# The causal mask of the row maxima: from a masked reduction on VectorE to a mask product on TensorE

### Which function is being tuned?

```python
def attention(x, ...):                      # the second layer
    ...
    scores = jnp.einsum('bqhd,bkhd->bhqk', q, k) * scale
    causal = jnp.tril(jnp.ones((s, s), dtype=bool))
    scores = jnp.where(causal[None, None], scores, jnp.finfo(scores.dtype).min)
    probs = jax.nn.softmax(scores, axis=-1)
    out = jnp.einsum('bhqk,bkhd->bqhd', probs, v).reshape(b, s, H)
    return out @ o_w
...
h = x + attention(rmsnorm(x, ln1_w), ...)
out = h + moe(rmsnorm(h, ln2_w), ...)
```

### Which lines change?

In the causal layer, `scores` now adds the diagonal tile's mask to the scores by a second matmul into the same PSUM bank (`mask` as the weights, the identity moving, 128 columns), and `maximum` takes a plain `tensor_reduce` over the same columns in both layers. The fused operation that added the `causal` table, wrote the sum back to PSUM and accumulated the minimum is gone, and the table with its two GpSimd operations. The room that it had goes to `ones`, `rope` and `rwt`, which no longer share or end a later region; `ones` is set at the start by GpSimd, so that VectorE's late `memset` and its semaphore go.

```diff
@@ -267,17 +267,18 @@
 
         small = Strip(SMALL_AT)
         ident, identr = small("ident", [P, P]), small("identr", [P, P], F32R)
-        below = small("below", [P, P])
-        causal = small("causal", [P, S])
+        ones, below = small("ones", [P, P]), small("below", [P, P])
         vcol = small("vcol", [P, 38])
         logits = small("logits", [P, B * NT, NE])
         mask = small("mask", [P, P], F32R)
+        rope = small("rope", [P, 2, NT, RD])
         modall = small("modall", [P, B, 2 * NC])
         gqk = small("gqk", [P, 1])
         sst, rst = small("sst", [P, NT]), small("rst", [P, 2, NT])
         sst2, rst2 = small("sst2", [P, NT]), small("rst2", [P, 2, NT])
         rsh = small("rsh", [P, 2, NT * 2 * H])
         nmax, rden = small("nmax", [P, 2, 2 * NT]), small("rden", [P, 2, NT, 2])
+        rwt = small("rwt", [P, NC, NE])
         rwh, rwl = small("rwh", [P, NC, NE], F32R), small("rwl", [P, NC, NE], F32R)
         rb = small("rb", [P, NE])
         row_of = small("row_of_slot", [P, NROUTED], I32)
@@ -330,10 +331,8 @@
         xh, xl = rest("xh", [P, NC, S], F32R), rest("xl", [P, NC, S], F32R)
         junk = rest("junk", [P, S])
         ssh = rest("ssh", [P, NT, 2 * H])
-        rope = rest("rope", [P, 2, NT, RD])
-        rwt = yt[:, 0, 0:NC * NE].rearrange("p (c e) -> p c e", e=NE)
         vrow = junk[:, 0:P]
-        wemb = at("w_emb", rest.where - 4 * (2 * NT * RD + NT * 2 * H + S + 2 * NC * S), [P, NC, 2 * D])
+        wemb = at("w_emb", rest.where - 4 * (NT * 2 * H + S + 2 * NC * S), [P, NC, 2 * D])
 
 
         last_ = Strip(WEIGHTS_AT)
@@ -361,7 +360,6 @@
         slot = work("slot", [P, 2, B * NT])
         slot_i, part_i = work("slot_int", [P, 2, B * NT], I32), work("part_int", [P, 2, 2, B * NT], I32)
         part = work("part", [P, 2, 2, B * NT])
-        ones = work("ones", [P, P])
         upto, tok1 = work("upto", [P, P]), work("token_plus_1", [P, B * NT])
         ef, rf, rtmp = work("expert_f", [P, NROUTED]), work("row_f", [P, NROUTED]), work("row_tmp", [P, NROUTED])
         assert work.where <= last_.where - ew_size * (2 * NR - 1)
@@ -370,7 +368,6 @@
 
         v_ld, v2_ld = sem("vectors_loaded"), sem("small_tables_loaded")
         c_ok, r_ok, m_ok = sem("constants_ready"), sem("rounded_constants_ready"), sem("vals_and_stack_set")
-        ones_ok = sem("ones_set")
         step = sem("dve_steps")
         vT, wemb_ld, mod_mm = sem("vectors_turned"), sem("w_emb_loaded"), sem("modulation_product")
         rw_ok, rw_hi, rw_lo = (sem(f"router_weights_{x}") for x in ("scaled", "hi", "lo"))
@@ -424,7 +421,7 @@
         def step_chunk(n):
             return STEP_EXPERTS + (n + 1) * NT
 
-        CONSTANTS, MEMORY = 9, 4
+        CONSTANTS, MEMORY = 8, 4
 
         def before(key, kind):
 
@@ -781,7 +778,6 @@
                         pe.wait_ge(h_n, NT * (j - B + 1))
                     turn(key, lambda t: res[:, t, c * P:(c + 1) * P])
                 elif kind == "upto":
-                    pe.wait_ge(ones_ok, 1)
                     ring.wait_free(pe, key)
                     bank = ring.bank(key)
                     nc.tensor.matmul(psum[:, bank, 0:P], ones[:, :], below[:, :], start=True, stop=True)
@@ -807,10 +803,15 @@
                 if M % STEPS_P == 0:
                     wait_stack(pe, M // STEPS_P)
                 sq.wait_free(pe, M)
-                n = (t + 1) * P if phase(k) == 2 else S
+                causal = phase(k) == 2
+                n = (t + 1) * P if causal else S
+                bank = sq.bank(M)
                 st = stack[0:XSTACK, :, h % NSTK]
-                sq.filled(nc.tensor.matmul(psum[:, sq.bank(M), 0:n], st[:, 0, t * P:(t + 1) * P], st[:, 1, 0:n],
-                                           start=True, stop=True), M)
+                last = nc.tensor.matmul(psum[:, bank, 0:n], st[:, 0, t * P:(t + 1) * P], st[:, 1, 0:n],
+                                        start=True, stop=not causal)
+                if causal:
+                    last = nc.tensor.matmul(psum[:, bank, t * P:n], mask[:, :], identr[:, :], start=False, stop=True)
+                sq.filled(last, M)
 
             def turn_max(p):
 
@@ -826,13 +827,13 @@
                     p = M // STEPS_P
                     pe.wait_ge(rows_ld[p % 2], 16 * (p // 2 + 1))
                 sk.wait_free(pe, M)
-                masked = phase(k) == 2
-                lo = t * P if masked else 0
+                causal = phase(k) == 2
+                lo = t * P if causal else 0
                 bank = sk.bank(M)
                 st = stack[0:XSTACK + 1, :, h % NSTK]
                 last = nc.tensor.matmul(psum[:, bank, lo:S], st[:, 1, t * P:(t + 1) * P], st[:, 0, lo:S],
-                                        start=True, stop=not masked)
-                if masked:
+                                        start=True, stop=not causal)
+                if causal:
                     last = nc.tensor.matmul(psum[:, bank, lo:lo + P], identr[:, :], mask[:, :], start=False, stop=True)
                 sk.filled(last, M)
 
@@ -1211,7 +1212,7 @@
         def _(pool):
             nc.gpsimd.memset(ident[:, :], 0.0).then_inc(c_ok, 1)
             nc.gpsimd.memset(vs[:, :, 0:P], 0.0).then_inc(c_ok, 1)
-            nc.gpsimd.memset(causal[:, :], 0.0).then_inc(c_ok, 1)
+            nc.gpsimd.memset(ones[:, :], 1.0).then_inc(c_ok, 1)
             nc.gpsimd.memset(below[:, :], 1.0).then_inc(c_ok, 1)
             pool.wait_ge(c_ok, 4)
             nc.gpsimd.affine_select(out=ident[:, :], in_=ident[:, :], compare_op=ALU.not_equal, fill=1.0, base=0,
@@ -1219,8 +1220,6 @@
 
             nc.gpsimd.affine_select(out=vs[:, 0, 0:P], in_=vs[:, 0, 0:P], compare_op=ALU.is_ge, fill=NEG, base=0,
                                     pattern=[[1, P]], channel_multiplier=-1).then_inc(c_ok, 1)
-            nc.gpsimd.affine_select(out=causal[:, S - P:], in_=causal[:, S - P:], compare_op=ALU.is_ge, fill=NEG, base=0,
-                                    pattern=[[-1, P]], channel_multiplier=1).then_inc(c_ok, 1)
 
             nc.gpsimd.affine_select(out=below[:, :], in_=below[:, :], compare_op=ALU.is_ge, fill=0.0, base=-1,
                                     pattern=[[1, P]], channel_multiplier=-1).then_inc(c_ok, 1)
@@ -1547,14 +1546,10 @@
             def maximum(M):
                 k, h, t = head_step(M)
                 sq.wait_full(dve, M)
+                n = (t + 1) * P if phase(k) == 2 else S
                 c = h % 2 * NT + t
-                out = nmax[:, M // STEPS_P % 2, c:c + 1]
-                if phase(k) == 1:
-                    sq.cleared(V.tensor_reduce(out, psum[:, sq.bank(M), :], AX.X, ALU.max, negate=True), M)
-                else:
-                    x = psum[:, sq.bank(M), 0:(t + 1) * P]
-                    sq.cleared(V.tensor_tensor_reduce(out=x, in0=x, in1=causal[:, (NT - 1 - t) * P:], scale=-1.0, scalar=-NEG,
-                                                      op0=ALU.add, op1=ALU.min, accum_out=out), M)
+                sq.cleared(V.tensor_reduce(nmax[:, M // STEPS_P % 2, c:c + 1], psum[:, sq.bank(M), 0:n], AX.X, ALU.max,
+                                           negate=True), M)
 
             for n in range(2):
                 V.memset(vals[n][:, :, :, :], 1.0).then_inc(m_ok, 1)
@@ -1600,9 +1595,6 @@
                                 V.tensor_scalar(w, w, vcol[:, 28 + n:29 + n], None, ALU.mult).then_inc(w2_sc, 1)
                         elif key[0] not in ("wo1", "wo2", "ws"):
                             beside(key)
-                    if k == LAST and m == 1:
-                        ring.wait_full(dve, ("v", LAST, NT - 1))
-                        V.memset(ones[:, :], 1.0).then_inc(ones_ok, 1)
 
             def lo_of_x(i):
                 dve.wait_ge(x_hi, i + 1)
```

### What does the profiler show before the change?

How to read it: one execution, slowest core, us unless ns; L and a number is a source line. 1 busy time by engine, 2 the same in 40 slices (tenths; PEclk the granted TensorE clock), 3 DMA queues, 4 the chain that set the end, 5 groups by cost and what they waited for, 6 DMA issues and landing times.

```text
span 1354.3 us, 18762 instructions
## 1 busy us (share of the span) xinstructions
PE 1186.5 (88%) x6091; PEld 834.9 (62%) x6091; DVE 754.5 (56%) x1833; ACT 563.4 (42%) x1232; POOL 291.7 (22%) x243
## 2 busy tenths in 40 slices
PE   4857989999999889999989889989898798999970
PEld 4734645665566446557667667656666677888860
DVE  4346377467545765566565666475625765444432
ACT  3215355445443555555454544444445432222210
POOL 2312222201210021001012101100133432555530
PEclk9968989999999999999999989999998999999995
DMA  6055333224312631343464444265368633556569
GB/s 235 1 182 186 109 116 126 84 63 156 110 47 75 209 119 48 136 156 84 140 206 132 147 157 128 75 211 157 102 234 282 207 102 101 109 110 110 111 125 332
DMA packets 92415, 186.82 MB, mean 138 GB/s; under 512 B 12800, under 2 KB 23456, under 8 KB 90784
## 3 DMA queue, kind: packets, MB, share of 16 engines
q1 hardware_dynamic: 83808, 165.68, 37.9%
q0 software_dynamic: 8512, 19.93, 7.9%
HBM read 115.84 MB, written 69.47 MB: 137 GB/s over the span
## 4 chain that ended last, share of the span: by engine, by line
PE 72%; DVE 10%; DMA 6%; ACT 5%; issue 4%; SPq 1%; POOL 1%; ACTq 0%; DVEq 0%; POOLq 0%
PE psum L849 13%; PE psum L670 9%; PE psum L672 7%; PE psum L671 7%; PE psum L833 6%; PE psum L812 6%; PE psum L679 3%; PE psum L925 3%; PE psum L927 3%; PE psum L926 3%; PE psum L952 2%; PE psum L954 2%; PE psum L953 2%; PE psum L759 1%; PE psum L895 1%
## 5 line engine op out<-in xcount | busy, mean ns | idle before, releaser
L1140 ACT ACTIVATE probs<-psum 128x512 f32<-128x512 f32 (+3 forms) x512 | 254.8, 516 | 233.6 <-PE psum L836 117.3
L833 PE MATMUL psum<-stack 97*128 97x512 f32 (+3 forms) x512 | 196.4, 384 | 30.4 <-ACT probs L1140 19.5
L1553 DVE TENSOR_REDUCE nmax<-psum 128x1 f32<-128x512 f32 x256 | 170.6, 685 | 90.9 <-PE psum L812 86.7
L812 PE MATMUL psum<-stack 96*128 96x512 f32 (+3 forms) x512 | 210.3, 416 | 7.1 <-DMA stack<-split_s 6.5
L849 PE MATMUL psum<-probs,vals 128*33 128x512 f32 (+3 forms) x1024 | 212.6, 538 | 0.0
L1556 DVE CUSTOM_DVE_ANT_0 psum<-psum,causal 128x128 f32<-128x128 f32 (+3 forms) x256 | 123.2, 503 | 18.7 <-PE psum L812 18.1
L833 PEld LDWEIGHTS psum<-stack 97*128 97x128 f32 x512 | 99.3, 194 | 54.1 <-ACT probs L1140 30.4
L812 PEld LDWEIGHTS psum<-stack 96*128 96x128 f32 x512 | 100.2, 196 | 41.6 <-issue 28.5
L849 PEld LDWEIGHTS psum<-probs,vals 128*33 128x33 f32 x1024 | 50.3, 113 | 101.8 <-issue 69.6
L670 PE MATMUL psum<-w_hi,xh 128*128 128x512 f32 (+1 forms) x256 | 95.3, 372 | 7.3 <-POOL xl L1233 5.6
L671 PE MATMUL psum<-w_hi,xl 128*128 128x512 f32 (+1 forms) x256 | 93.8, 367 | 0.0
(11 more groups left out here) (235 smaller groups left out, 2358.9 us busy)
## 6 DMA issues: line engine op xcount, KB each, us to landing
stack<-split_s SPq DMA_DIRECT2D x384, 128.0 KB, 3.1
split_s<-split SPq DMA_DIRECT2D x64, 512.0 KB, 2.8
xt<-in_x_dram SPq DMA_DIRECT2D x4, 1024.0 KB, 5.7
x_s<-yt SPq DMA_DIRECT2D x4, 1024.0 KB, 5.0
xt<-x_s SPq DMA_DIRECT2D x4, 1024.0 KB, 5.1
yt<-in_x_dram SPq DMA_DIRECT2D x4, 1024.0 KB, 5.6
res<-x_s SPq DMA_DIRECT2D x4, 1024.0 KB, 7.8
acc_s<-yt SPq DMA_DIRECT2D x4, 1024.0 KB, 5.9
```

The source lines that it names most:

```text
L812: sq.filled(nc.tensor.matmul(psum[:, sq.bank(M), 0:n], st[:, 0, t * P:(t + 1) * P], st[:, 1, 0:n], start=True, stop=True), M)
L833: last = nc.tensor.matmul(psum[:, bank, lo:S], st[:, 1, t * P:(t + 1) * P], st[:, 0, lo:S], start=True, stop=not masked)
L1140: sk.cleared(nc.scalar.activation(probs[:, M % NX, lo:S], psum[:, sk.bank(M), lo:S], ACT.Exp, scale=SCALE), M)
L1553: sq.cleared(V.tensor_reduce(out, psum[:, sq.bank(M), :], AX.X, ALU.max, negate=True), M)
```

### What were the times without the change?

| | |
|---|---|
| time, median of 3 runs (lowest to highest) | 1354.78 us (1354.19 to 1356.03) |
| the profiled execution: its own time, and its span | 1356.03 us, 1354.3 us |
| TensorE busy, matmuls | 1186.5 us (88%) |
| VectorE busy | 754.5 us (56%) |
| ScalarE busy | 563.4 us (42%) |
| chain that ended last | PE 72%, DVE 10%, DMA 6%, ACT 5% |
| TensorE idle from 600 to 980 us until a VectorE result, all lines | 26.1 us |
| TensorE idle from 600 to 980 us until a ScalarE result | 4.4 us |

### Faster or slower?

Run time went up by 1.0%.

| | before | after |
|---|---|---|
| time, median (lowest to highest) | 1354.49 us (1352.37 to 1356.03) | 1369.9 us (1363.52 to 1371.3) |
| ratio, 95% interval | | 1.0102 (1.007 to 1.0134) |
| profiled execution: own time, span, mean granted clock of TensorE | 1356.03, 1354.3 us, 0.957 | 1359.9, 1358.2 us, 0.965 |
| TensorE busy | 1186.5 us | 1200.5 us |
| VectorE busy | 754.5 us | 742.7 us |

The change made the kernel slower by 1.0%. The profiled execution of after is 10 us faster than the median of after: of the six executions with a recorded clock it had the highest mean (0.965 and 1359.9 us; the others 0.961 and 1363.52, 0.960 and 1366.21, 0.958 and 1368.76, 0.957 and 1371.3, 0.955 and 1371.05). The median and the range of after in the table are those of four executions, without the two at 1359.9 and 1366.21 us; over all six the median is 1367.5 us.

A forecast was written before the change was run, and what follows sets the result against it. The prediction took TensorE to bound the second attention stage: 1354.8 us, plus 23 us for 256 added matmuls, minus 7 us of waits for VectorE, gave 1371 us, range 1358 to 1385 us.

The forecast's parts named there:

- TensorE is the bound: Second attention stage: TensorE sets the pace, busy 203.0 of the 220 us from 640 to 860, against 130.6 for VectorE.
- no slack: TensorE in the second attention stage: it has no spare time there for the 256 added matmuls of 128 columns.
- strongest way to the other side: Matmul almost hidden (0.05 us, 13 us in all), most of 26 us waits removed: about 1347 us; faster by over 0.2%: 0.13.
- 0.09 us a matmul: Added mask matmuls on TensorE: estimated 0.09 us each, 23 us for 256, bounds 15 and 38 us.
- what VectorE gives up: VectorE's maxima: 848 ns of masked reduction and accumulator read become 685 ns, freeing about 0.16 us a step, some 40 us.
- the 7 us given back: TensorE's waits for VectorE from 600 to 980 us sum to 26.1 us; a quarter goes, 7 us.
- the prediction's premise: Second attention stage: scores run fourteen steps ahead of their use, hiding VectorE's speed at one maximum.
- the moved tables: Moved tables and sooner GpSimd set-up: worth under 1 us, as they lie beside loads.

### Why was the prediction right in its result, and where its steps missed?

The forecast was 1371 us, slower, by a sum of +23 us for 256 more matmuls and -7 us for a lighter VectorE. The kernel took 1369.9 us, ratio 1.0102 (1.007 to 1.0134).

**The main cause.** The slowdown is the 256 extra mask matmuls on TensorE, the engine that sets the pace of the causal attention. With them alone, and VectorE's masked reduction left as it was, the kernel took 1368.58 us against 1354.74 us, the whole of the loss. The stage of the causal attention, with the time lost at the half clock taken off, grew from 388.3 us to 402.5 us with the matmuls alone and to 401.1 us with the full change.

**Right: TensorE is the bound, and the matmul doesn't hide among its neighbours.** At the full clock a step with no wait in it got longer by 0.11 to 0.12 us at each width of the scores; one of 512 columns went from 0.53 us to 0.65 us. What the prediction had as "no slack" was wrong, though: TensorE stood idle for 33.2 us of this stage, and the matmuls took up 8 us of that. So the net price of a matmul, 0.055 us, is near the 0.05 us of the prediction's strongest way to the other side; the kernel didn't get faster by it, since the lighter VectorE, which was to remove most of TensorE's waits, took only 1.9 us off them by itself (33.2 to 31.3 us).

**Wrong size: 0.09 us a matmul.** The prediction read the price of such a matmul as the distance from its start to the next start, 0.07 to 0.15 us, and took 0.09, which is 23 us for 256. On the engine it is 0.11 us, 28 us in all, since the new matmul delays the one after it as well: the next scores matmul takes 0.28 us to its successor where it took 0.23. It was read from the old mask matmul of the transposed scores, in front of four transposes that one row sums up and in front of the value products, where this half of the price isn't seen. It isn't a price of columns: with 32 moving columns instead of 128 the kernel took 1367.92 us, and a step of 512 columns 0.64 us at the shortest in both. What stays the same between the two is the load of the next weights, which starts when the short matmul starts and has only that matmul to hide behind. That this load is what costs the 0.11 us is argued and not shown: it fits the steps, but no run varied the load by itself. The Trainium skill (TensorE: Matmul & The Clock Gate, "LDWEIGHTS (loading the stationary operand)") gives the nanoseconds of a load as its columns divided by 1.2, whatever the rows, an estimate of 107 ns for 128 columns; the traces agree with it in the 0.11 us of one matmul and the 0.105 us of each further one. They don't agree for every load of 128 columns: four transposes of 97 moving columns in the kernel before load 128 columns each, and their starts lie only 0.08 us apart (0.50 us for the four, 0.25 us for one; their load records are 0.14 us long, those of the mask 0.19 us):

```profile
719.21 0.50 PE L759 MATMUL psum<-ident,o_pair 97*128 97x97 f32 x4
...
719.49 0.42 PE L812 MATMUL psum<-stack 96*128 96x384 f32 x1
```

**Wrong: what VectorE gives up.** The prediction added the masked reduction's 706 ns and its accumulator read's 142 ns to 848 ns, and had 40 us freed by a plain reduction of 685 ns. The read starts together with the next operation and mostly overlaps it: three maxima in a row took 1.63 us before and 1.55 us after. VectorE's busy time fell by 11.8 us in all, from 754.5 us to 742.7 us, not by 40.

**Right in size, wrong in its cause: the 7 us given back.** The prediction let a quarter of TensorE's waits for VectorE go by the relief of VectorE. The waits of TensorE in the stage did fall, from 33.2 to 24.4 us. But they fell to 25.3 us with the matmuls alone, when VectorE did all that it did before. TensorE's own longer steps filled waits that it had anyway: it came later to results that had been late. So of 22 us more busy time in the stage, 14 came out as time (busy and idle together 355.1 + 33.2 before, 377.2 + 25.3 with the matmuls alone). The plain reduction alone took the kernel to 1349.2 us, ratio 0.9968 (0.994 to 0.9996), and only 1.4 us of that is in the stage at the full clock. Much of the rest looks like the clock: TensorE ran at half of it for 10.2 us of the stage against 20.5 before, and the two profiled spans times their mean granted clocks, an estimate of the time at the full clock, are 1347.4 x 0.961 = 1295 us and 1354.3 x 0.957 = 1296 us. Why the clock differed stays open. This fits the prediction's premise that the scores, 14 steps ahead, hide VectorE's speed at a maximum. On top of the matmul the reduction brought nothing that the times can show: 1368.42 us with both, 1368.58 us with the matmul alone; in the stage at the full clock it is 1 to 2 us (402.5 us with the matmul alone, 400.5 and 401.1 us with both).

**Not contradicted: the moved tables are worth under 1 us.** With the matmul and the reduction but every table and the set-up in their old places the ratio was 1.0087 (1.0059 to 1.0115), the same as the full change's 1.0102 within an uncertainty of about 4 us, which is too wide for the 1 us itself.

That the sum came out so near is luck: its two errors have opposite signs, a gross price too low by 5 us (23 against 28), and 7 us more absorbed than was subtracted (28 gross against 14 net). Of the 14 us that didn't come out, 8 are waits that fell; the other 6 never show as busy time of the stage, which rose by 22 us and not by 28. The 28 is the price of an undisturbed step times 256, but 15 of the new matmuls run ahead of the stage and others beside a wait; how the 6 us split stays open. How far the waits absorb isn't a fixed share either: with the mask matmul made three times over the kernel took 1407.44 us, so that the first 256 cost 0.055 us each and the 512 further ones 0.075 us, always under the 0.105 to 0.12 us that TensorE spends on one in an undisturbed step, while its idle time in the stage went 33.2, 25.3, 14.9 us. Why the further ones still found 10 us to fill stays open.

### What carries over to other kernels?

Price an added matmul by the whole distance over its neighbours, from the start of the operation ahead of it to the start of the second one behind it: here a short matmul also delayed its successor, and cutting its columns from 128 to 32 gave back nothing that the times can show. On an engine that is busy for 92% of a stage, subtract from the gross price what the longer work fills of the engine's own waits (here 14 of 28 us came out for the first 256 matmuls, and 8 us of waits went) before crediting any other engine's relief. And take an engine's relief from the distance of starts, not from the sum of the instructions' durations.

### What did the runs show of the hardware that I had not expected?

- VectorE's accumulator read (0.14 us) starts together with the next VectorE operation: the next operation's start lies 0.47 and 0.52 us after that of a masked reduction of 384 columns, which is itself 0.56 and 0.60 us long. The fused operation costs 0.03 us more than the plain reduction, not 0.16.
- Two executions of the changed kernel differ by 11 us, with different mean granted clocks: 1359.9 us at 0.965 and 1371.05 us at 0.955. In the causal stage the clock was at 1.2 GHz instead of 2.4 GHz for 20.5 us in the profiled execution of before and for 10.2 us in that of after. One such stretch of before began while TensorE waited 2.11 us for VectorE's normalised rows: the scores matmul of 512 columns behind it took 0.78 us, where it takes 0.40 us otherwise:

```profile
777.12 1.12 PE L679 MATMUL psum<-ident,res 128*128 128x128 f32 x4 [2.11 <-DVE res L1520]
777.89 0.78 PE L812 MATMUL psum<-stack 96*128 96x512 f32 x1
```
